# Edges scattered in input order, with the layer 0 and 2 pass run target pair by target pair between the blocks of the scatter

## The diff under test

The blocks take consecutive edges of the input, 1375 each, so the targets of a block are few tiles; the positions and the keys, worked out in the old layout, are turned into the new one by a write to HBM and a read back. Each source tile's rows get 256 rows of padding before them. The histogram that gives the window starts is worked out among the first six blocks instead of beside all 75, and so are the tables of starts, the first layer norm and the clearing of the sums. Windows are counted back from the end of each group. The pass loops over target pairs n outside and source tiles q inside, in four batches of 6 or 7 source tiles, double-buffered, and its instructions stand between those of the blocks: in the six blocks of turn m, pair m - 1 gets its batches 0, 1, 2 at the blocks 3, 4, 5, and its batch 3 at block 1 of turn m + 1. A batch's windows are loaded once the block count `landed` has reached 6n + 7, which POOL posts for a block after it has issued the next one. The last two pairs run after the last block. Each (q, n) result is added from PSUM to the sums by DVE (325 times, where before 25 results were added by POOL), and the window loads leave out the last 64 words of a row. A general path for input that is not sorted, or needs more than one round, stays behind conditions. The core of the diff:

```diff
+        g["agg_e3"] = sb("agg_e3", [NP, NT, 3 * D + 1])
+        stream = ctx.enter_context(ExitStack())
+        g["stream"], g["stream_sems"] = stream, []
+        with ExitStack() as edges:
+            g["edges"], g["rank_sems"] = edges, []
...
+            scatter_and_sum(nc, g)
+        rounds = nc.values_load(g["rounds_i"][0:1, 0:1], min_val=1, max_val=MAX_ROUNDS + 1)
+        with nc.If(rounds > 1):
+            with nc.Fori(1, rounds) as rnd:
...
         g["agg_e"] = sb("agg_e", [NP, NT, D])
         g["agg_1"] = sb("agg_1", [NP, NT, D])
-        g["cnt_src"] = sb("cnt_src", [NP, NT])
-        g["cnt_dst"] = sb("cnt_dst", [NP, NT])
-        prep(nc, g)
-
         g["hs"] = sb("h_parts", [NP, NT, 3 * D + 1], BF16)
-        rounds = g["rounds"]
-        pass_by_src(nc, g, rounds)
         after_l0(nc, g)
-        pass_by_dst(nc, g, rounds)
+        stream.close()
...
+                sp.wait_ge(meta_ready, 1)
+                sp.dma_start(g["meta_line"].rearrange("(i t) w -> i t w", t=ET), meta[:]).then_inc(meta_out, 16)
+                sp.wait_ge(meta_out, 16)
+                sp.dma_start(g["meta_b"][:], g["meta_line"].rearrange("(n i c) w -> i n c w", i=EP, c=CHUNK)).then_inc(meta_in, 16)
+                sp.wait_ge(pos_ready, 1)
+                sp.dma_start(g["pos_line"].rearrange("(i t) -> i t", t=ET), pos_i[:]).then_inc(pos_out, 16)
+                sp.wait_ge(pos_out, 16)
+                by_block = g["pos_line"].rearrange("(n i c) -> i n c", i=EP, c=CHUNK)
+                sp.dma_start(g["pos_b"][:, 0:SIX, :], by_block[:, 0:SIX, :]).then_inc(pos_in0, 16)
+                sp.dma_start(g["pos_b"][:, SIX:NB, :], by_block[:, SIX:NB, :]).then_inc(pos_in1, 16)
...
+def in_stream(engine, prepare, project, beside, open_batch, step, close):
+
+
+
+    def block(m, i):
+
+        return m * SIX + i, i % SUB, m * (SIX // SUB) + i // SUB
+
+    def alone_block(m, i):
+        prepare(*block(m, i))
+        project(*block(m, i))
+
+    def with_batch(m, i, n, f):
+        q0, q1 = BATCHES[f]
+        prepare(*block(m, i))
+        open_batch(n, f)
+        step(n, q0)
+        project(*block(m, i))
+        for q in range(q0 + 1, q1):
+            step(n, q)
+
+    def six(m, first):
+        alone_block(m, 0)
+        if first:
+            alone_block(m, 1)
+        else:
+            with_batch(m, 1, m - 2, 3)
+        alone_block(m, 2)
+        for f in range(3):
+            with_batch(m, SUB + f, m - 1, f)
+
+    for i in range(SIX):
+        alone_block(0, i)
+        beside(i)
+    six(1, True)
+    with engine.Fori(2, NG - 1) as m:
+        six(m, False)
+    alone_block(NG - 1, 0)
+    with_batch(NG - 1, 1, NG - 3, 3)
+    alone_block(NG - 1, 2)
+    for n in (NG - 2, NG - 1):
+        for f, (q0, q1) in enumerate(BATCHES):
+            open_batch(n, f)
+            for q in range(q0, q1):
+                step(n, q)
+    close()
...
+                def load(b, j, turn):
+                    if isinstance(b, int) and b < SUB:
+                        return
+                    if isinstance(b, int) and b == SIX + SUB - 1:
+                        tables()
+                    sp.wait_ge(row_done, b - SUB + 1)
+                    alone(sp, g)
+                    sp.dma_start(ea[j][:], g["ea_v"][:, bass.ds(b, 1), :, :].rearrange("i n c d -> i (n c) d")).then_inc(ea_there[j], 16)
...
+                def open_batch(n, f):
+                    q0, q1 = BATCHES[f]
+                    if isinstance(n, int) and n == NG - 1:
+                        sp.wait_ge(landed, NB)
+                    else:
+                        sp.wait_ge(landed, n * SIX + SIX + 1)
+                    alone(sp, g)
+                    at_least(sp, freed, pairs_before_last(n, f))
+                    alone(sp, g)
+                    sp.reg_load(starts[0:2 * (q1 - q0)], g["first_tab"][bass.ds(n, 1), 2 * q0:2 * q1])
+                    for i in range(2 * (q1 - q0)):
+                        at_row = sp.snap(starts[i], min_val=0, max_val=N_ROWS - WIN)
+                        sp.dma_start(window[:, f % 2, i // 2, i % 2, :, :],
+                                     g["rows"][bass.ds(at_row, WIN), 0:ROW0].rearrange("(i j) e -> i j e", j=2)
+                                     ).then_inc(filled[f], 16)
+
+                in_stream(sp, load, nothing, nothing, open_batch, nothing, nothing)
...
+                def block_out(it, j, follows):
+                    pool.wait_ge(row_done, it * SUB + j + 1)
+                    alone(pool, g)
+                    for t in range(CHUNK):
+                        nc.gpsimd.indirect_dma_start(
+                            g["rows"], bass.IndirectOffsetOnAxis(ap=posbuf[j][:, t:t + 1], axis=0),
+                            rowbuf[j][:, t, :], None).then_inc(moved[j], 16)
+                    if follows:
+
+                        pool.wait_ge(moved[j - 1], (it if j == 0 else it + 1) * (16 * CHUNK))
+                        pool.sem_inc(landed, 1)
+
+                for j in range(SUB):
+                    block_out(0, j, j > 0)
+                with pool.Fori(1, NB // SUB) as it:
                     for j in range(SUB):
-                        pool.wait_ge(row_done, it * SUB + j + 2)
-                        alone(pool, g)
-                        for t in range(CHUNK):
-
-                            nc.gpsimd.indirect_dma_start(
-                                g["rows"], bass.IndirectOffsetOnAxis(ap=posbuf[j][:, t:t + 1], axis=0),
-                                rowbuf[j][:, t, :], None).then_inc(moved[j], 16)
-                for j in range(SUB):
-                    pool.wait_ge(moved[j], 16 * CHUNK * steps_n)
-        g["rounds"] = nc.values_load(g["rounds_i"][0:1, 0:1], min_val=1, max_val=MAX_ROUNDS)
+                        block_out(it, j, True)
+                pool.wait_ge(moved[SUB - 1], NB // SUB * 16 * CHUNK)
+                pool.sem_inc(landed, 1)
...
+                def prepare(b, j, turn):
+                    act.wait_ge(ea_there[j], turn * 16 + 16)
+                    if not (isinstance(b, int) and b < SUB):
+
+                        act.wait_ge(moved[j], turn * (16 * CHUNK))
...
+                def step(n, q):
+                    k = n * NT + q
+                    act.wait_ge(made, k + 1)
...
+                    last.then_inc(low_done, 1)
+                    if before(n, q, 1):
+                        copy_matrix(*before(n, q, 1))
+                    if q == 0:
...
+                def beside(b):
+                    if b == SUB - 1:
+                        nc.vector.memset(agg_t[:], 0.0)
+                        nc.vector.memset(agg_e3[:], 0.0)
...
+                        link(nc.vector.tensor_copy(dst_bases[:, :, NT], g["tile_bases"][:]))
+                        layer_norm_relu(nc, dve, link, sqrt_in, sqrt_out, 0, slice(0, NT), g["x"], h, g["centred"], g["stat"], g["std"])
+                        dve.sem_inc(normed, 1)
+                    for s in hist_at.get(b, ()):
+                        at_least(dve, hist_added, s)
+                        for out, of in ((oh_q, q16), (oh_p, p16)):
+                            last = nc.vector.tensor_tensor(out[:], of[:, s * cols:(s + 1) * cols].unsqueeze(1).to_broadcast([EP, NT, cols]),
+                                                           keys16[:].unsqueeze(2).to_broadcast([EP, NT, cols]), ALU.is_equal)
+                        last.then_inc(hist_onehots, 1)
+                    if b == SIX - 1:
+                        tables()
+
...
+                def open_batch(n, f):
+                    (q0, q1), half2 = BATCHES[f], f % 2
+                    sz = q1 - q0
+                    dve.wait_ge(filled[f], (n + 1) * (32 * sz))
+
+                    at_least(dve, low_done, pairs_before_last(n, f))
+                    at_least(dve, hots, pairs_before_last(n, f))
...
+                def weigh(n, q):
...
+                def flush(n, q):
+                    k = n * NT + q
+                    dve.wait_ge(freed, k + 1)
+                    at_least(dve, flushed, k)
+                    out = ps_out[slot3(q)]
+                    nc.vector.tensor_tensor(agg_t[:, q, 0:NP], agg_t[:, q, 0:NP], out[0:D, T0:T0 + NP], ALU.add)
+                    nc.vector.tensor_tensor(agg_e3[:, q, :], agg_e3[:, q, :], out[0:NP, 0:3 * D + 1], ALU.add).then_inc(flushed, 1)
+
+                def step(n, q):
+                    k = n * NT + q
+
+                    at_least(dve, freed, k - RING + 1)
+                    both_one_hots(nc, g, hot[:, q % RING, :, 0:NP, :], g["keys"][:, q:q + 1, :, bass.ds(n * 2, 2), :]
+                                  .rearrange("p o k w j -> p (o k) w j")).then_inc(made, 1)
+                    if before(n, q, 3):
+                        flush(*before(n, q, 3))
+                    weigh(n, q)
...
+                def use_matrix(n, q):
+                    k, f = n * NT + q, batch_of(q)
+                    i, last_n = q - BATCHES[f][0], isinstance(n, int) and n == NG - 1
```

(126 more changed lines are left out.)

1019 lines of the change are left out of this document (582 added, 437 removed).

## The program it belongs to

```python
edge_index = jnp.stack([src, dst])
h = jnp.maximum(_layernorm(x, axis=-1), 0.0)
x = x + _L0_gnn_ref(h, edge_index, edge_weight)         # sum over src of exp(-w) * h[dst]
h = jnp.maximum(_layernorm(x, axis=-1), 0.0)
x = x + _L1_gnn_ref(h, W, b, src, dst)                  # mean over dst of h[src], then dense
h = jnp.maximum(_layernorm(x, axis=-1), 0.0)
x = x + _L2_gnn_ref(h, edge_index, edge_attr_64, ...)   # sum over src of edge_attr, then MLP
h = jnp.maximum(_layernorm(x, axis=-1), 0.0)
x = x + _L3_gnn_ref(h, edge_index, edge_attr_64, ...)   # mean over src of an MLP of (h[dst], edge_attr)
```

## Where the time went without the edit

| | before |
|---|---|
| time, median of 3 runs | 3313.84 us (3312.83 to 3314.25) |
| the profiled execution's own time / span | 3317.74 us / 3315.9 us |
| mean granted TensorE clock | 0.772 |
| PE busy | 2147.1 us (65%) |
| DVE busy | 1646.2 us (50%) |
| ACT busy | 1152.6 us (35%) |
| POOL busy | 1147.7 us (35%) |
| indirect DMAs on POOL | 825, 1029.3 us busy |
| matmuls that build the matrices | 3900, 504.0 us busy |

### Profiler output for the unedited kernel

The page is one execution under the profiler, slowest core; times in us unless marked ns, Lnnn a source line. Parts: engine busy times, 40 slices in busy tenths (PEclk is TensorE's granted clock), DMA queues, the critical chain, the costliest instruction groups (busy, mean ns, idle before and its releaser), DMA issues. The chain is left out here.

```text
span 3315.9 us, 60883 instructions
## 1 busy us (share of the span) xinstructions
PE 2147.1 (65%) x18284; PEld 1702.9 (51%) x18284; DVE 1646.2 (50%) x3154; ACT 1152.6 (35%) x2987; POOL 1147.7 (35%) x1110
## 2 busy tenths in 40 slices
PE   0032332333223323229999999999699879999998
PEld 0022222222222222217777777777577668888886
DVE  6932222222222222244554544545589677777774
ACT  0000000000000000116666666666355435555554
POOL 0077888888888878840000000000122100000000
PEclk9555555555555555559999999999799879999998
DMA  1022222222222222234444444444000026676762
GB/s 54 0 74 67 80 79 67 79 71 75 79 67 79 76 72 79 69 95 126 126 126 126 124 127 128 125 125 126 0 0 0 0 59 202 194 203 198 207 192 83
DMA packets 272654, 319.95 MB, mean 96 GB/s; under 512 B 79211, under 2 KB 246123, under 8 KB 272623
## 3 DMA queue, kind: packets, MB, share of 16 engines
q1 hardware_dynamic: 206623, 250.55, 26.0%
q0 software_dynamic: 66000, 69.02, 8.1%
HBM read 249.49 MB, written 69.03 MB: 96 GB/s over the span
## 5 line engine op out<-in xcount | busy, mean ns | idle before, releaser
L555 POOL DMA_INDIRECT sorted_rows<-rowbuf,posbuf x825 | 1029.3, 1248 | 421.5 <-issue 421.5
L530 PE MATMUL ps_q<-w1a_bot_twice,ea_t 128*125 128x128 f32 x900 | 232.7, 436 | 811.9 <-ACT ea_t L300 732.6
L530 PEld LDWEIGHTS ps_q<-w1a_bot_twice,ea_t 128*125 128x125 f32 x900 | 201.8, 324 | 861.3 <-ACT ea_t L300 764.5
L777 PE MATMUL ps_mat<-one_hots,weighted 128*128 128x125 bf16 x3900 | 504.0, 294 | 62.6 <-ACT weighted L812 56.0
L812 ACT ACTIVATE weighted<-one_hots,low_weights 128x125 bf16<-128x125 bf16 x1300 | 476.4, 564 | 49.4 <-DVE one_hots L661 48.8
L431 DVE TENSOR_TENSOR rest<-ea,rowbuf 125x704 f32<-125x704 f32 x75 | 67.3, 898 | 838.6 <-ACT rowbuf L295 838.4
L777 PEld LDWEIGHTS ps_mat<-one_hots,weighted 128*128 128x128 bf16 x3900 | 435.7, 116 | 64.3 <-DVE weighted L758 63.0
L295 ACT ACTIVATE rowbuf<-ea 125x704 bf16<-125x704 f32 x75 | 59.2, 790 | 1147.6 <-DMA sorted_rows<-rowbuf,posbuf 1118.0
L1067 PE MATMUL ps_msg_t<-by_src,msg 128*64 128x125 f32 x2600 | 349.6, 276 | 0.0
L844 POOL TENSOR_TENSOR agg_t<-agg_t,staged_t 64x125 f32 x25 | 11.2, 449 | 822.5 <-ACT staged_e L829 822.5
L1083 ACT ACTIVATE turned<-ps_turn 125x512 bf16<-125x512 bf16 x325 | 194.0, 597 | 259.4 <-PE ps_turn L1044 257.7
(11 more groups left out here) (221 smaller groups left out, 2864.7 us busy)
## 6 DMA issues: line engine op xcount, KB each, us to landing
window<-sorted_rows SPq DMA_DIRECT2D x1300, 165.0 KB, 2.5
ea<-in_edge_attr_dram SPq DMA_DIRECT2D x75, 343.8 KB
sorted_rows<-rowbuf,posbuf POOLq DMA_INDIRECT x825, 3.5
x<-in_x_dram SPq DMA_DIRECT2D x1, 781.2 KB
out_dram<-x SPq DMA_DIRECT2D x3, 250.0 KB
src_i<-in_src_dram SPq DMA_DIRECT2D x1, 402.8 KB
dst_i<-in_dst_dram SPq DMA_DIRECT2D x1, 402.8 KB
ew<-in_edge_weight_dram SPq DMA_DIRECT2D x1, 402.8 KB
```

What stands on the lines that cost most here:

```text
L530: last = nc.tensor.matmul(ps_q[:, a, 0:w], ea_t[0:w, a, 0:EP], wa2[0:w, 0:w], start=True, stop=True)
L555: nc.gpsimd.indirect_dma_start(g["rows"], bass.IndirectOffsetOnAxis(ap=posbuf[j][:, t:t + 1], axis=0), rowbuf[j][:, t, :], None).then_inc( ...
L777: last = nc.tensor.matmul(ps_mat[ring(n)][:, w, :], weighted[:, n, a, :, s], hot[:, n, OF_SRC, 0:NP, s], start=(j == 0 and a == 0), stop=( ...
```

## Forecast, written ahead of the run

POOL's scatter, beside PE's pass, plus gate latency was to set each turn. Start 183 + 130, eleven turns of 118 (1298), last blocks and gate 40, last pairs 134, what follows 972: 2757, so about 2760 us, range 2650 to 2890.

## Measured

New time over old: 0.8792, so faster.

The kernel after the change takes 2912.48 us (median of 4 runs, 2908.77 to 2916.39) against 3313.34 us before (4 runs, 3309.78 to 3314.25). The ratio is 0.8792, 95% interval 0.8775 to 0.8809: 401 us less, a faster kernel. The prediction said 2760 us, range 2650 to 2890: the direction held, the time lies 22 us outside the range. The profiled execution has a span of 2907.0 us at a mean granted clock of 0.863.

A forecast was written before the change was run, and what follows sets the result against it.

The forecast's parts named there:

- the work behind the pass: What follows the end of the layer 0 and 2 pass on PE: 972 us, taken from the kernel before.
- The start: Before the turns: scatter starts near 183 us after the positions' HBM round trip, then first six blocks take about 130.
- the first six blocks, with histogram, tables and layer norm, take about 130: Work between the scatter's start near 183 us and the first turn, put at about 130 us.
- The turn: Six blocks woven with one pair's batches: 118 us through gate, load, batches and store, 16 above POOL's own; eleven make 1298.
- a block of about 5 us: Block work ahead of each batch and one behind, within the turn's loop: 5 us each.
- The gate: Latency that overlap does not hide: 17 us from block 6n's landing until posted, 13 us to load a batch.
- The end: After the eleven turns: the last three blocks and the gate 40 us, the last two pairs 134.
- The last two pairs 134: The last two target pairs of the pass, after the turns: 134 us; PE work is 67 us per pair.
- The rival: PE granted 0.51 of its clock, engines waiting: turn some 170 us, total about 3340 us; slower by over 0.2%: 0.04.
- POOL's own floor: POOL's scatter of six blocks per turn: 102 us, 17.1 each, with one-hot DVE operations leaving POOL's issue alone.

## Afterwards

### Why the time fell by 401 us, and not by 550

**Main cause of the gain: the overlap.** With all other parts of the change kept and only the pass for layers 0 and 2 put back behind the 75 blocks, the kernel took 3654 us, where the kernel before took 3330 beside it and the change, by its ratio, some 2927. Overlap gives some 730 us and the rest of the change costs some 325. The prediction's direction and mechanism, POOL's scatter hidden beside PE's pass, are right: the pass ended 151 us after the last store, instead of 900.

The sum of the prediction was 2757 us, 150 short of the profiled span of 2907. What it had for the work behind the pass, 972 us, fits the measured 973 by luck in part: in the kernel before it was 965. The rest lies in these terms:

**The start (predicted 183 + 130 us, measured 374.5 for the seventh block: 61 too low).** The first row was ready at 187 us, near the prediction. The step that failed is "the first six blocks, with histogram, tables and layer norm, take about 130": they take 187.5. The prediction gave no sum for the 130. The 25 histogram steps, formerly spread over all 75 blocks beside POOL, stand behind the fourth, fifth and sixth block, with DVE and PE taking turns on one buffer, 3.83 us per step, 96 us in all. With a second buffer for the one-hots alone the seventh block came 39 us sooner and the ratio to the kernel before fell from 0.8792 to 0.8666. Behind the histogram stand the tables, 34 us, and for 27.3 us of them DVE waits for SP, which writes the starts to HBM, reads the places of the padding back into registers and issues 25 stores of padding. No run took this wait away.

**The turn (predicted 118 us, measured 123.5: 60 too low over eleven turns).** Close in size, but for the wrong reason. The prediction took the turn for a loop through the gate and POOL, with "a block of about 5 us" in it and 2.68 us for each (q, n), and by the same prices the compute work alone would be 25 x 2.68 + 6 x 5 = 97 us. With POOL's 11 indirect DMAs per block replaced by one plain store, and the windows loaded from a fixed table, the turn was still 119.5 us: that is the line of the compute engines. At full pace a (q, n) takes 2.42 us, less than before; 25 are 60.5 us, so six blocks cost 59 us, 9.8 each and not 5. Much of that is not the block's instructions but the order. DVE's add of a block's projection stands behind the batch's first (q, n), and PE's projection stands behind the matmuls of that (q, n). So PE first waits for DVE's weighted one-hots, behind the block's preparation on DVE; then DVE waits for PE to run those matmuls and the projection; and then PE waits for the next one-hots. DVE's waits for the projection are 273.6 us in nine turns, some 30 us per turn. The timeline after the change shows one such place:

```profile
1058.64 0.68 DVE L1063 TENSOR_TENSOR one_hots<-iota,keys_of_windows 128x1000 bf16<-128x1000 f16 x1
...
1060.92 1.55 PE L945 MATMUL ps_mat<-one_hots,weighted 128*128 128x125 bf16 x12 [3.04 <-DVE weighted L847]
...
1064.06 1.76 PE L893 MATMUL ps_x<-w1a_bot_twice,ea_t 128*125 128x128 f32 x12
...
1065.86 0.96 DVE L742 TENSOR_TENSOR rowbuf<-ps_x,b1a_on_all 125x384 f32<-125x384 f32 x2 [5.49 <-PE ps_x L893]
1066.73 0.67 DVE L1063 TENSOR_TENSOR one_hots<-iota,keys_of_windows 128x1000 bf16<-128x1000 f16 x1
...
1068.99 1.55 PE L945 MATMUL ps_mat<-one_hots,weighted 128*128 128x125 bf16 x12 [3.17 <-DVE weighted L847]
```

From one one-hot operation to the next it is 8.1 us, where the pace inside a batch is 2.42. With that add alone moved behind the third (q, n), the turn was 117.2 us, of which 15.4 were waits for windows: by estimate the line had fallen from 119.5 to 101.8 us. That still leaves nearly 7 us for each block and not 5.

**The gate (predicted 17 us to post and 13 to load).** The 17 us failed: with the read of the starts out of the way, windows are issued 2.5 to 2.8 us after the end of the block's last issue, so landing and post together take no longer, and posting it earlier in POOL's program changed the time by nothing that can be measured (0.8763, 0.8726 to 0.8801, beside 0.8792). Instead the read of a batch's window starts into SP's registers, which the prediction left out, takes 3.5 us in one turn and 7 in the next, 5.3 on the mean. With the starts read ahead of the waits, the turn fell from 123.5 to 119.5 us and the ratio to 0.8587. So the 4 us above the compute line come from this read.

**The end (predicted 174 us from the last turn to the end of the pass, measured 201: 27 too low).** "The last two pairs 134" failed: alone, a pair takes 78 us (first keys at 1770.9 and 1848.9), not 67, and DVE waits six times for a batch's windows between 1785 and 1935 us, 30.9 us in all. With the starts read ahead of the waits the pair took 73 us. The prediction took the old pass, with PE 100% busy, as the pattern for a loop that loads its windows in bursts behind a register read; with the pass run behind the 75 blocks for all 13 pairs it was 88 us each.

**The rival** was that PE falls to 0.51 of its clock and a turn takes 170 us. It was not so, but not absent: the granted clock in the turns is 0.78, between the 0.51 of the old scatter and the 1.00 of the old pass, and just behind a place where PE idled 3 us the four matmuls of a sum take 1.09 us where they take 0.64 in the middle of a batch:

```profile
1051.29 0.64 PE L927 MATMUL ps_sums<-mat,h_now 125*64 125x125 f32 x4
...
1062.40 1.09 PE L927 MATMUL ps_sums<-mat,h_now 125*64 125x125 f32 x4
```

That is part of the 9.8 us per block. How much of it the clock makes and how much the waits was not separated: no run held the clock up and kept the waits. Where DVE's add was moved later the clock rose too, from 0.77 to 0.82 over nine turns.

**POOL's own floor** was put at 102 us per turn, on the claim that the one-hot kind of DVE operation leaves its issue alone. That rested on one pair of rows, misread: the cast of those rows had ended at 943.80 us, before the long issue began at 944.25. What ran on DVE then was this:

```profile
943.84 0.89 DVE L438 TENSOR_TENSOR rowbuf<-rest,rowbuf 125x704 bf16<-125x704 f32 x1
```

And the one-hots do lengthen issues: the mean issue between 1000 and 1400 us went from 1.24 to 1.36 us, and with 0.30 us between issues 66 of them are 110 us. It did not matter for the turn of the change, whose compute line of 119.5 us is above that.

### What to carry to other kernels

When two stages are woven into one program, price the seams: an in-order engine that waits at a seam for another's whole pass-through hands the delay on to the others, and here a block that had been put at 5 us cost 9.8. Put the consumer of a long cross-engine chain some steps later than the producer, and read addresses ahead of the wait that gates their use. Work that was free beside the old bottleneck (here a histogram under the scatter) has to be priced anew when it is gathered in front of the overlap.

### What the runs showed of the hardware that was not expected

- Reading 14 window starts from HBM into SP's registers takes 3.5 us in one turn and about 7 us in the next, 5.3 us on the mean or 0.4 us per register: the difference between two runs that differ only in where the read stands (gaps of 6.0 to 6.4 and 9.6 to 9.9 us against 2.5 to 2.8, over ten turns each). Why it alternates is open.
- A semaphore post that stands behind POOL's 11 indirect DMAs in the program, and in front of the next block's, lets its waiter through while the recorded issues of the 11 before it are still running: windows issued at 1263.6 us, issues recorded until 1271.3. With the starts read ahead, the windows were issued within 3.5 us of the end of the gating block's last issue in all twelve turns, with the next block's issues running some 15 us longer.
- POOL's indirect DMAs are recorded at 1.19 us each when DVE does nothing (36 of 36 between 1000 and 1300 us), and of those beside a one-hot operation with two SBUF inputs two thirds take over 1.3 us (42 of 64), up to 2.4. The Trainium skill's page "SBUF — State Buffer", section "Who interferes with whom", says that a DVE instruction with two SBUF inputs contends with a GpSimd instruction that reads SBUF. These rows agree with it if an indirect DMA issue is such an instruction; the same section says that a `tensor_tensor` was not seen to stall a DMA, and with that they do not agree.
- What decides in these rows is mostly whether the issue begins while such an operation runs. In the kernel before, between 900 and 1400 us, 39 of the 41 issues that began inside a DVE operation with two SBUF inputs (the one-hots and the two that split the attributes), 0.2 us or more before its end, took over 1.3 us, and none of the other 282 did. None of ten issues beside the histogram's one-hots was lengthened: each began ahead of the one-hot operation or in its last 0.12 us. Beside the same one-hots after the change (236 to 335 us) it was 18 of 18, 2.0 us each, and none of the other 20. Beside the batches, the weighting of the one-hots counted in (1000 to 1400 us), it was 64 of 77, and 11 of the other 140, which this does not explain.
